# The first table looked up ahead of all units, and a last unit in two halves

### What does this kernel compute?

```python
# ids [2048, 32]; tables of 12500, 1250 or 1000 rows of 256, f32
e = stack([tbl_f[ids[:, f]] for f in range(32)], axis=1)     # [2048, 32, 256]
dots = einsum('bnd,bmd->bnm', e, e)
z = dots[:, iu, ju]                                          # pairs i < j: 496
h = concatenate([z, dense_ctx], axis=1)                      # 512
h = maximum(h @ W_top1 + b_top1, 0)                          # 512
h = maximum(h @ W_top2 + b_top2, 0)                          # 256
y = h @ W_top3                                               # [2048, 1]
```

### What does the change do?

The table look-ups go from steps 1, 3, 5, 7, 9 to steps 0, 2, 4, 6, 8, so that the first stands ahead of the turning of unit 0; the quads begin at step 8 in place of 9, and as the fifth quad of each step counts from there, the first tile's dense layers come one step earlier too. The first half of the last unit (gather 52) is turned at the last step, ahead of that step's quads, and copied by VectorE; the second half (gather 53) behind the one quad that the first half completes, into other PSUM banks, copied by VectorE and ScalarE, and two quads follow it.

```diff
@@ -74,8 +74,8 @@
 
 
 
-LOOK_AT = {2 * n + 1: (2 * n, 2 * n + 1) for n in range(N_LOOK)}
-DOTS_FROM = 2 * N_LOOK - 1
+LOOK_AT = {2 * n: (2 * n, 2 * n + 1) for n in range(N_LOOK)}
+DOTS_FROM = 2 * N_LOOK - 2
 QUADS_A_STEP = 5
 
 
@@ -118,12 +118,15 @@
     return sum(not by_dve(v) for v in range(u))
 
 
-def unit_spans(u):
-
-    spans, at = [], 0
-    while at < UNIT:
+HALF_QUADS = (UNIT * LAST_UNIT + P) // F // QUAD
+
+
+def unit_spans(u, at=0, end=UNIT):
+
+    spans = []
+    while at < end:
         row, slot = divmod(UNIT * u + at, F)
-        left = UNIT - at
+        left = end - at
         if slot or left < F:
             piece = (at, row, 1, slot, min(F - slot, left))
         else:
@@ -213,8 +216,14 @@
         dots_ps = [ps(f"dots_ps{k}", [P, GROUP, P]) for k in range(2)]
 
         def turned_rows(u, h):
-
-            return xt_ps[h][:, 0, :] if u == LAST_UNIT else xt_ps[u % 2][:, h, :]
+            return xt_ps[u % 2][:, h, :]
+
+
+        def last_rows(e, h):
+
+            if e == 0:
+                return xt_ps[LAST_UNIT % 2][:, h, 0:P]
+            return (xt_ps[1 - LAST_UNIT % 2][:, 0, 0:P], banks[0][:, 0, :])[h]
 
 
         banks = [ps(f"bank{k}", [P, 4, P]) for k in range(4)]
@@ -334,13 +343,26 @@
             def turn_unit(u):
 
                 if u >= 2:
-                    wait_copied(u if u == LAST_UNIT else u - 1)
+                    wait_copied(u - 1)
                 for e in range(2):
                     g = 2 * u + e
                     pe.wait_ge(gathered[g], 16)
                     for h in range(HALVES):
                         last = pe.transpose(turned_rows(u, h)[:, e * P:(e + 1) * P], X[:, g % X_RING, h * P:(h + 1) * P],
                                             ident[:, :])
+                last.then_inc(turned, 1)
+
+            def turn_half(e):
+
+                if e == 0:
+                    wait_copied(LAST_UNIT - 1)
+                else:
+                    wait_copied(LAST_UNIT)
+                    pe.wait_ge(y_ready, 1)
+                g = 2 * LAST_UNIT + e
+                pe.wait_ge(gathered[g], 16)
+                for h in range(HALVES):
+                    last = pe.transpose(last_rows(e, h), X[:, g % X_RING, h * P:(h + 1) * P], ident[:, :])
                 last.then_inc(turned, 1)
 
             def keep_warm(turns):
@@ -446,6 +468,8 @@
                             spread_ids(n)
                 if step != LAST_UNIT:
                     turn_unit(step)
+                else:
+                    turn_half(0)
                 if quads_until(step) > quads_until(step - 1):
                     wait_copied(step)
                     dots(quads_until(step - 1), quads_until(step))
@@ -462,9 +486,12 @@
                     layer2(0)
                 if what == "layer3":
                     layer3(0)
-            turn_unit(LAST_UNIT)
-            wait_copied(UNITS)
-            dots(quads_until(UNITS - 1), QUADS)
+            pe.wait_ge(xt_by_dve, copied_by_dve(LAST_UNIT) + 1)
+            dots(quads_until(UNITS - 1), HALF_QUADS)
+            turn_half(1)
+            pe.wait_ge(xt_by_dve, copied_by_dve(LAST_UNIT) + 2)
+            pe.wait_ge(xt_by_act, copied_by_act(UNITS))
+            dots(HALF_QUADS, QUADS)
             keep_warm(WARM_LAST)
             turn_c(TILES - 1, EARLY_BLOCKS)
             for k in EARLY_BLOCKS:
@@ -484,10 +511,10 @@
                                    xt_ps[u % 2][:, :, at:at + rows * slots].rearrange("p h (b f) -> p h b f", f=slots))
             return done
 
-        def copy_last_turned(engine_copy, h):
-            for at, row, rows, slot, slots in unit_spans(LAST_UNIT):
+        def copy_last_turned(engine_copy, e, h):
+            for at, row, rows, slot, slots in unit_spans(LAST_UNIT, e * P, (e + 1) * P):
                 done = engine_copy(XT[:, h, row:row + rows, slot:slot + slots],
-                                   turned_rows(LAST_UNIT, h)[:, at:at + rows * slots].rearrange("p (b f) -> p b f", f=slots))
+                                   last_rows(e, h)[:, at - e * P:at - e * P + rows * slots].rearrange("p (b f) -> p b f", f=slots))
             return done
 
         def copy_dots(engine_copy, g, samples):
@@ -571,6 +598,11 @@
                 if by_dve(step):
                     dve.wait_ge(turned, step + 1)
                     copy_turned(dve.tensor_copy, step).then_inc(xt_by_dve, 1)
+                if step == LAST_UNIT:
+                    dve.wait_ge(turned, UNITS)
+                    for h in range(HALVES):
+                        done = copy_last_turned(dve.tensor_copy, 0, h)
+                    done.then_inc(xt_by_dve, 1)
                 for q in LOOK_AT.get(step, ()):
                     if q + ONEHOT_RING < CHUNKS:
                         make_onehot(q + ONEHOT_RING)
@@ -588,8 +620,8 @@
                         relu1(0, m)
                 if what == "layer2":
                     relu2(0)
-            dve.wait_ge(turned, UNITS)
-            copy_last_turned(dve.tensor_copy, 0).then_inc(xt_by_dve, 1)
+            dve.wait_ge(turned, UNITS + 1)
+            copy_last_turned(dve.tensor_copy, 1, 0).then_inc(xt_by_dve, 1)
             for g in range(groups_until(UNITS - 1), GROUPS):
                 group_dots(g)
             turn_z(TILES - 1)
@@ -658,8 +690,8 @@
                     relu2(0)
                 if what == "layer3":
                     out(0)
-            act.wait_ge(turned, UNITS)
-            copy_last_turned(copy, 1).then_inc(xt_by_act, 1)
+            act.wait_ge(turned, UNITS + 1)
+            copy_last_turned(copy, 1, 1).then_inc(xt_by_act, 1)
             for g in range(groups_until(UNITS - 1), GROUPS):
                 group_dots(g)
             operand(TILES - 1)
```

### What did one profiled run look like?

The page is one execution under the profiler, slowest core; times in us unless marked ns, Lnnn a source line. Parts: engine busy times, 40 slices in busy tenths (PEclk is TensorE's granted clock), DMA queues, the critical chain, the costliest instruction groups (busy, mean ns, idle before and its releaser), DMA issues.

```text
span 113.3 us, 1810 instructions; the slowest of 8 cores (111.3 to 113.3 us)
## 1 busy us (share of the span) xinstructions
PE 102.6 (91%) x682; PEld 93.4 (82%) x682; DVE 38.7 (34%) x94; ACT 36.9 (33%) x108; POOL 72.9 (64%) x117
## 2 busy tenths in 40 slices
PE   3994159999999999999989999999999999977992
PEld 3983147889878888898879999999999989975990
DVE  0007800034323223010025363648714354447321
ACT  4400020026035035042222545376534165544021
POOL 4788988888888888898888888888889300000000
PEclk9999555799999999999999999999999999999999
DMA  5698999999999972233222332233223300000000
GB/s 56 194 231 208 223 233 250 205 249 207 255 215 379 365 240 75 64 97 94 85 65 81 93 93 72 75 93 93 78 69 93 93 0 0 6 0 0 0 0 0
DMA packets 4382, 13.96 MB, mean 123 GB/s; under 512 B 1763, under 2 KB 1764, under 8 KB 3621
## 3 DMA queue, kind: packets, MB, share of 16 engines
q1 hardware_dynamic: 1782, 6.78, 25.0%
q0 software_dynamic: 2592, 7.08, 22.2%
HBM read 13.85 MB, written 0.00 MB: 122 GB/s over the span
## 4 chain that ended last, share of the span: by engine, by line
PE 81%; DMA 11%; ACT 2%; POOL 1%; issue 1%; DVE 1%
PE bank L369 33%; PE dots_ps L385 26%; PE xt_ps L342 11%; DMA X<-joined,rows_sb 9%; PE bank L411 7%; PE bank L423 3%; DMA ids_sb<-ids 2%; PE bank L431 1%; POOL X L321 1%; ACT Z L604 1%; PE dots_ps L356 1%; ACT XT L604 1%; PE xt_ps L402 0%; DVE XT L489 0%; DVE T L529 0%
## 5 line engine op out<-in xcount | busy, mean ns | idle before, releaser
L321 POOL DMA_INDIRECT X<-joined,rows_sb x54 | 51.5, 954 | 15.3 <-POOL pace L319 13.6
L369 PE MATMUL bank<-onehot,stage 125*128 125x256 f32 x160 | 38.0, 399 | 0.0
L369 PEld LDWEIGHTS bank<-onehot,stage 125*128 125x128 f32 x160 | 31.9, 202 | 4.7
L385 PE MATMUL dots_ps<-XT 128*128 128x128 f32 x256 | 31.9, 276 | 1.0 <-DVE XT L489 0.6
L385 PEld LDWEIGHTS dots_ps<-XT 128*128 128x128 f32 x256 | 30.1, 192 | 1.7 <-DVE XT L489 0.8
L513 DVE TENSOR_TENSOR onehot<-dots_ps,row_of 125x1024 f32<-125x1024 f32 x10 | 12.0, 1222 | 28.6 <-PE bank L369 20.2
L342 PE MATMUL xt_ps<-ident,X 128*128 128x128 f32 x108 | 16.5, 280 | 5.1 <-DMA X<-joined,rows_sb 5.1
L319 POOL MEMSET pace<- 128x320 f32 x53 | 20.0, 378 | 0.1
L342 PEld LDWEIGHTS xt_ps<-ident,X 128*128 128x128 f32 x108 | 12.7, 143 | 6.8 <-DMA X<-joined,rows_sb 5.9
L604 ACT ACTIVATE XT<-xt_ps 128x432 f32<-128x432 f32 (+27 forms) x52 | 12.4, 323 | 16.6 <-PE xt_ps L342 15.0
L604 ACT ACTIVATE Z<-dots_ps 32x128 f32<-32x128 f32 x32 | 12.4, 387 | 14.8 <-PE dots_ps L385 12.2
(11 more groups left out here) (35 smaller groups left out, 21.4 us busy)
## 6 DMA issues: line engine op xcount, KB each, us to landing
stage<-tbl SPq DMA_DIRECT2D x5, 896.0 KB
w_sb<-w SPq DMA_DIRECT2D x1, 1024.0 KB
X<-joined,rows_sb POOLq DMA_INDIRECT x54, 11.0
stage<-tbl SPq DMA_DIRECT2D x5, 104.0 KB
w_sb<-w SPq DMA_DIRECT2D x1, 512.0 KB
ids_sb<-ids SPq DMA_DIRECT2D x1, 54.0 KB, 1.8
ids_row<-ids_looked SPq DMA_DIRECT2D x1, 5.0 KB
dense_sb<-dense_ctx SPq DMA_DIRECT2D x1, 16.0 KB
```

The costliest lines, as they stand in the source:

```text
L321: pool.indirect_dma_start(X[:, g % X_RING, :], None, joined, bass.IndirectOffsetOnAxis(rows_sb[:, g:g + 1], 0)).then_inc(gathered[g], 16)
L369: last = pe.matmul(look_ps[n % 2][h], chunk_of(q)[:, r, h * P:(h + 1) * P], onehot[q % ONEHOT_RING][0:TABLE_P, r, :], start=(c == 0 and r ...
L385: last = pe.matmul(dots_ps[g % 2][:, place, :], rows, rows, start=(h == 0), stop=(h == HALVES - 1))
```

### How long did it take before?

| | before |
|---|---|
| time, median of 3 | 115.45 us (115.1 to 115.57) |
| profiled execution's own time | 115.06 us |
| its span, slowest core | 113.3 us (all cores 111.3 to 113.3) |
| TensorE matmul busy | 102.6 us, 91% |
| GpSimd busy | 72.9 us, 64% |
| VectorE, ScalarE busy | 38.7 us, 36.9 us |
| TensorE in the chain that ended last | 81% |
| DMA in that chain | 11% |

### What did the forecast say?

The prediction took TensorE, 81% of the chain, to bound the kernel, idle before the first products; 115.45 us less 4.7 saved there gives about 110.8 us, 8 in 10 between 109.0 and 113.0, faster 0.93.

### Faster or slower?

Change in run time: -4.1%.

The kernel after the change takes 110.55 us (median of 6 runs, 109.92 to 111.6) against 115.21 us for the kernel before in the same comparison: ratio 0.9588, 95% interval 0.955 to 0.9627, so 4.7 us less.

A forecast was written before the change was run, and what follows sets the result against it.

The forecast's parts named there:

- The main cause: Before the first products TensorE waits 3.89 us for gather 0 and 1.21 for gather 1; products ahead of unit 0 save 4.7.
- the sum: Whole kernel: 115.45 us less 4.7 saved at the start, about 110.8 us.
- what is gained before the first products moves everything behind them: From the first products on, TensorE works almost without a break, 81% of the chain, so the early gain shifts all the rest.
- Start of the first products: At the start: first one-hot there at about 10.3 us, first table landing at 10.5 to 12.5, say 11.2.
- Length of the first products: First table's products keep 9.5 us, since the clock stays at 0.50 (1.2 GHz); they end near 20.7.
- the shift with the last gathers: At the end: last gather issued at 88.18, last unit turned by 100.3, so a five-microsecond shift runs into no gather.
- The halves: Last unit: halving does little; TensorE waits 0.63 us for its copies now and about as long for the second half's.
- The other side: At the start: first table lands no earlier than gather 1, products begin at 15.7 or later, 115.3 us; no separate chance given.

### Why was the prediction right?

The forecast was 110.8 us (109.0 to 113.0) and the kernel takes 110.55 us. The main cause is the one it gave: TensorE does the first table's products while it would have waited for gathers. But the number is closer than the reasoning. Two terms of the sum gave too small a gain, and a third effect, new waits behind, was left out; they cancelled, and that is luck. Where the forecast took its 4.7 us, with the first products and unit 0 (the first two gathers, turned) both done, the cores were 6.6 us ahead in the mean, and about 2 us of that was lost again behind it. (The sum was made on core 1, which before reached that point at 25.85 us, 1.1 behind the mean; that took a part of the two terms back.) The forecast also missed a condition.

**The main cause.** Before, TensorE stood 4.5 to 6.4 us in front of gathers 0 and 1, which it could turn only at 12.7 to 15.8 us, while the tables (the five that are loaded whole and looked up as products) are loading. After, the first table's products fill that time: they start at 9.76 us in the mean of the eight cores, not 15.75. With the five look-ups and the quads a step earlier and the last unit left whole, the kernel took 110.78 us (ratio 0.9579); with the last unit's halves alone it took 115.07 (0.9983); with all look-ups early and the quads at their old step it took 109.96 (0.9561). Whichever other part is left out, the gain stays, and without the look-ups' new place it is gone. So the gain is in the look-ups' place; no run moved them with both other parts left out.

**The condition.** The forecast argued that what is gained before the first products moves everything behind them. That holds only because all five look-ups moved. With only the first table's look-up moved the kernel took 115.29 us (ratio 1.0042), though its products started at 9.7 us: it then turned three units in a row while gathers still took over ten microseconds to land, and on its slowest core stood 5.6 us in front of gathers 2 to 5. What the change really does is to put products ahead of unit 0 as well, and still keep one table's products, some 7 us of work, ahead of each further pair of units as long as the gathers lag.

**Start of the first products: too late in the forecast.** The forecast took the first table to land at 10.5 to 12.5, say 11.2, from the transfer rate, and the products to start there. Measured, the products start at 9.34 to 10.55; on some cores the table holds them (0.6 to 1.0 us), on others the first one-hot (0.6 us). The mean is 9.76, so that is 1.4 us more gain than the sum had.

**Length of the first products: too long in the forecast.** The forecast kept their 9.5 us, since the clock was at 1.2 GHz while TensorE idled. Measured, they take 7.97 us in the mean: 7.1 to 7.2 at full clock on four cores, 8.6 to 8.8 on the other four, where the clock falls for a while all the same; before, the mean was 9.00. The kernel before, given useless transposes in its idle time, ran them in 7.07 us on seven of eight cores and took 114.07 us (ratio 0.9917): in the time of the slowest core the clock by itself is worth 1.0 us of the 4.7, and the other 3.7 came only with useful work in the gap. In the mean of all cores' spans the useless transposes gave 1.6 us (112.3 to 110.7), about a third of what the earlier look-ups and quads gave (112.3 to 107.5).

**Waits behind them: missing from the forecast.** The forecast compared the shift with the last gathers, where there is ample room (the last is issued at 88.35 us and turned at 96.96), and not with the early ones, and put the waits there at nothing. TensorE, now six microseconds ahead, meets gathers 2, 3 and 7 before they have landed: 1.3 us of waits in the mean, 2.8 on the slowest core, where the third products then ran at the low clock as well (8.76 us, not 7.07).

**The account, in means over the cores.** Earlier start 6.0, shorter products 1.0; less 1.3 of new waits, 0.2 for that one slower look-up, and about 0.45 left over, chiefly turns that now stand singly between two waits (0.44 us for two, against 0.22 in a run of eight): 5.1 us at the first quad, as measured (57.44 to 52.34). Of that, 0.44 goes to the unit that is now turned behind the first quads (the first dot products) and not ahead of them, and a little over 0.1 is not traced. The spans are 4.5 us shorter.

**The halves.** That turning and copying the last unit in halves would do little came out as forecast: the wait for the last copies goes from 0.63 to 0.52 us, and from the turning of the last unit but one to the end it is 16.46 us before (96.84 to 113.3) and 16.38 after (93.42 to 109.8).

**The other side.** The forecast priced, at 115.3 us, that the first table would land no earlier than gather 1. It lands well ahead: the products start by 10.55 us on every core, and gather 1 is turned at 14.37 us at the earliest before the change. But a wait that only changes its name does occur, at just that time (115.29 us), when the first look-up alone moves.

### What carries over to other kernels?

When an engine idles for a slow stream of transfers, move work whose data has landed into that gap, and then follow the same stream on: the next transfers are the next thing that the engine meets, and if nothing stands between them the gain is lost again at once. Weigh the new position of the work against every early landing, not only the last. Filling a gap with idle motion to hold the clock is worth trying apart from this, since it tells how much of the loss was the clock: here about a fifth of the gain in time, and a third in the mean of the cores' spans.

### What did the runs show of the hardware?

While the tables load, at 200 to 300 GB/s in all, a gather of 128 rows issued by GpSimd takes 10.8 us to land (gather 1 before, on core 1, issued at 4.90) and up to 14.3 us (gather 7 after, on core 7, issued at 14.68), against a median of 2.9 us over all 54 gathers of core 7 after the change and 2.7 us for the quickest. On that core the tables' loads are issued from 1.71 us and the first table's products run from 9.37, while gather 0, issued at 3.31 and an eighth of a table's size, lands at 12.8. The Trainium skill, in "DMA: Bandwidth & Descriptors", section "Issuing engines are not separate DMA queues", says that transfers from all issuing engines end up on the same 16 DMA engines and interleave; these latencies agree: gather 23 of the same core, issued at 40.31 us when the loads are nearly through, takes 2.8 us.

TensorE's clock fell to 0.50 (1.2 GHz) behind gaps of only 1.2 to 1.4 us, in places where the engine had been at work for microseconds before: at 29.3 us on core 7 after the change (wait of 1.39 us, after 8 us at work), and at 16.4 us on core 7 of the kernel before with its idle time filled (waits of 1.29 and 0.52 us with eight transposes between). Before the first products a shorter wait was followed by a fall too: on core 2 after the change, 0.62 us behind 2 us of spreading ids, the clock was 1.00 up to 11.0 us and 0.50 from 12 to 14. Other cores with waits of the same length kept it: core 1 after the change waited 1.55 us, until 19.14, and ran the next products in 7.07 us. What decides between them no run here shows. Each of the falls at 29.3 and 16.4 us cost 1.7 us (8.76 less 7.07), and since the slowest of eight cores sets the time, one core is enough: core 7's span after the change is 109.8 us, the others' at most 108.1. The Trainium skill, in "TensorE: Matmul & The Clock Gate", section "What's actually happening", describes the low clock as the default state, which activity releases; the trace agrees, with the clock back at 1.00 by 33.0 to 34.5 us on core 7 after the change under steady products.
